# Regrouping TensorE's order in an attention kernel: paired weighted sums, shared PSUM rooms, three query buffers

**Profile.** One profiled execution on the slowest core, in us unless ns is written; L12 is line 12 of the kernel. 1 busy time (PEld: TensorE's weight loads), 2 busy tenths in 40 slices (PEclk: granted clock), 3 DMA queues, 4 the chain that ended last, 5 costly groups with the idle time before them and its releaser, 6 DMA issues.

```text
span 1152.7 us, 18587 instructions
## 1 busy us (share of the span) xinstructions
PE 1108.0 (96%) x5856; PEld 570.0 (49%) x5856; DVE 822.2 (71%) x1004; ACT 710.3 (62%) x1273; POOL 826.4 (72%) x261
## 2 busy tenths in 40 slices
PE   6999799999999999999999999999999999888995
PEld 5984444444444444444445444444444444226884
DVE  6989676868686867676868685868686767327875
ACT  4540466666666666666666666666666666654664
POOL 1342387979797979797978888888888888552443
PEclk9995699999999999999999999999999999989999
DMA  4130101010101010101010101010101010007541
GB/s 144 58 126 1 28 1 29 1 29 1 29 1 29 0 28 0 29 0 28 0 29 0 28 0 29 0 28 0 29 0 28 1 29 1 1 17 216 166 132 55
DMA packets 36461, 38.89 MB, mean 34 GB/s; under 512 B 5040, under 2 KB 22064, under 8 KB 36400
## 3 DMA queue, kind: packets, MB, share of 16 engines
q1 hardware_dynamic: 36400, 38.23, 11.5%
HBM read 12.78 MB, written 4.19 MB: 15 GB/s over the span
## 4 chain that ended last, share of the span: by engine, by line
PE 87%; DVE 4%; issue 4%; POOL 2%; ACT 1%; DMA 1%; SPq 0%; POOLq 0%; DVEq 0%; ACTq 0%
PE s_ps L886 26%; PE o_ps L895 21%; PE mx_ps L830 20%; PE mx_ps L812 9%; PE den_ps L906 8%; DVE max_part L650 3%; PE s_ps L802 1%; POOL chunk_sum L305 1%; PE mx_ps L886 1%; POOL o_t L478 1%; PE o_ps L802 1%; DMA x_in<-x 1%; POOL chunk_sum L300 0%; ACT probs L579 0%; DMA q_op<-neg_t 0%
## 5 line engine op out<-in xcount | busy, mean ns | idle before, releaser
L650 DVE TENSOR_REDUCE max_part<-mx_ps 128x1 f32<-128x1024 f32 x502 | 589.5, 1218 | 214.2 <-PE mx_ps L830 214.0
L585 ACT ACTIVATE probs<-s_ps 128x512 f32<-128x512 f32 x960 | 544.2, 597 | 283.3 <-PE s_ps L886 257.9
L300 POOL TENSOR_TENSOR chunk_sum<-probs 128x2048 f32<-128x2048 f32 x93 | 426.4, 4585 | 184.5 <-ACT probs L585 112.5
L886 PE MATMUL s_ps<-q_op,k_op 98*128 98x512 f32 x980 | 388.9, 438 | 9.3 <-ACT probs L579 5.2
L830 PE MATMUL mx_ps<-k_op,q_op 96*128 96x512 f32 x1004 | 321.0, 415 | 1.4 <-DVE rot_b L692 0.8
L886 PEld LDWEIGHTS s_ps<-q_op,k_op 98*128 98x128 f32 x980 | 174.0, 190 | 295.6 <-ACT probs L585 254.7
L305 POOL TENSOR_TENSOR chunk_sum<-chunk_sum,probs 128x2048 f32<-128x2048 f32 x62 | 284.6, 4591 | 9.0 <-POOL chunk_sum L300 7.1
L895 PE MATMUL o_ps<-probs,v_sb 128*32 128x512 f32 x2048 | 270.6, 606 | 1.4 <-ACT o_sb L551 1.2
L830 PEld LDWEIGHTS mx_ps<-k_op,q_op 96*128 96x128 f32 x1004 | 190.5, 196 | 65.5 <-DVE max_part L650 29.4
L906 PE MATMUL den_ps<-chunk_sum,ones 128*32 128x512 f32 x768 | 102.9, 609 | 2.4 <-POOL chunk_sum L305 2.4
L895 PEld LDWEIGHTS o_ps<-probs,v_sb 128*32 128x32 f32 x2048 | 41.2, 108 | 96.8 <-issue 61.6
(11 more groups left out here) (80 smaller groups left out, 742.3 us busy)
## 6 DMA issues: line engine op xcount, KB each, us to landing
q_op<-q_hi SPq DMA_DIRECT2D x128, 64.0 KB, 2.0
x_in<-x SPq DMA_DIRECT2D x16, 256.0 KB, 2.6
q_op<-q_lo SPq DMA_DIRECT2D x64, 64.0 KB, 2.0
att_t<-q_hi SPq DMA_DIRECT2D x16, 256.0 KB, 3.3
att_t<-q_lo SPq DMA_DIRECT2D x16, 256.0 KB, 3.4
xe_in<-x SPq DMA_DIRECT2D x16, 256.0 KB, 2.8
out<-o_t SPq DMA_DIRECT2D x16, 256.0 KB, 2.4
wqkv<-w_qkv_t SPq DMA_DIRECT2D x4, 288.0 KB, 4.4
```

What stands on the lines that cost most here:

```text
L300: first = on.tensor_tensor(at, probs[:, ring[0], :], probs[:, ring[1], :], ALU.add)
L585: nc.scalar.activation(probs[:, i % PRING, h * QB:(h + 1) * QB], s_ps[:, h % 2, :], ACT.Exp, scale=SCALE).then_inc(exp_done, 1)
L650: nc.vector.tensor_reduce(max_part[:, h * UT + u, keys:keys + 1], unit_room(g, k), AX.X, ALU.max).then_inc(mx_reduced, 1)
L886: nc.tensor.matmul(dst, k_op[:, c * P:(c + 1) * P], q_op[:, b, h, :], start=True, stop=True).then_inc(qk_done, 1)
```

**Starting point.**

| what | value |
|---|---|
| median of 3 runs | 1154.16 us (1152.76 to 1155.19) |
| the profiled execution | 1154.46 us, span 1152.7 us |
| TensorE busy | 1108.0 us, 96% |
| VectorE busy | 822.2 us, 71% |
| ScalarE busy | 710.3 us, 62% |
| GpSimd busy | 826.4 us, 72% |
| chain that ended last | TensorE 87%, VectorE 4%, issue 4%, GpSimd 2% |
| granted TensorE clock from 144 us to 964 us | 1.00 in every stretch read |

**Task.**

```python
# x: 1 x 2048 x 512
qkv = layernorm(x) @ w_attn.T
q, k, v = split(qkv, [512, 544])           # 16 heads of 32; one k, one v
q = q * cos + rotate(q) * sin              # the same for k
scores = einsum('bhqd,bkd->bhqk', q, k) * 32 ** -0.5
out = einsum('bhqk,bkd->bhqd', softmax(scores), v)
x = x + layernorm(out @ w_out.T)
w = weight * scale_weight[:, None]
x = x + layernorm(layernorm(x) @ w.T + bias)
```

**Modification.** STEPS becomes one string. Weighted sums stand in pairs, most with a denominator sum right behind them. A maximum unit is 512 keys wide and there are 64 of them in a group (the first group's stay 1,024 wide). The six PSUM rooms outside o_ps and den_ps become one tensor: three rooms of 512 for scores, three for maxima. Query operands have three buffers, filled two groups ahead. VectorE takes its reciprocals straight from den_ps, at fixed places among the units, and ScalarE's copy den_sb is gone. The feed-forward weight is loaded after the groups' DMA, scaled by GpSimd in the last group, and split on ScalarE after the last exponent.

```diff
-STEPS = ("wsstss", "uusswsusu", "swsusus", "wssuustsu",
-         "suswss", "uusstssw", "sswss", "uusswss",
-         "uusswsus", "uswsusus", "wsususs", "ustsususw",
-         "sususwus", "sususwsu", "sustssw", "sstssw")
+STEPS = ("uuwwtusususussuussus"
+         "uwwususususususususu"
+         "tuuuswwusuusussussus"
+         "wwtsusussuusussusu"
+         "wwusussuusussuussu"
+         "suwwtusussusuussus"
+         "uwuuuswtusususussussu"
+         "usususussuswwtss")
+LATE_TOTALS = 2
+TAKE_STEP = 2
+ROUND_STEP = 10
+INV_UNITS = (20, 24, 24, 24)
+FINISH_SUM = 2
...
-        q_op = sb("q_op", [AROWS, 2, HG, QB], F32R)
+        q_op = sb("q_op", [AROWS, QBUFS, HG, QB], F32R)
...
-        s_ps = psum("s_ps", [P, 2, QB])
-        mx_ps = psum("mx_ps", [P, 2, 2 * QB])
+        work_ps = psum("work_ps", [P, 2 * ROOMS, QB])
...
+        def unit_room(k):
+
+            return work_ps[:, ROOMS + (k + 1) % ROOMS, :]
+
+        def score_room(b, i):
+
+            return work_ps[:, (HG * KC * b + i) % ROOMS, :]
...
             def take(g):
 
                 act.wait_ge(pv_done, (g + 1) * KC)
                 wait(act, att_ready, 2 * g)
                 nc.scalar.activation(o_sb[:], o_ps[:], ACT.Copy).then_inc(o_taken, 1)
-                act.wait_ge(den_done, (g + 1) * SUMS)
-                nc.scalar.activation(den_sb[:], den_ps[:], ACT.Copy).then_inc(den_taken, 1)
...
-                nc.vector.reciprocal(rden[:, cols], den_sb[:, cols]).then_inc(den_inv, 1)
+                nc.vector.reciprocal(rden[:, cols], den_ps[:, cols]).then_inc(den_inv, 1)
...
+                else:
+                    if k >= ROOMS:
+                        pe.wait_ge(mx_reduced, units_before(g) + k - ROOMS + 1)
+                    elif k == 2:
+                        pe.wait_ge(neg_lo_taken, g)
+                    mm = nc.tensor.matmul(unit_room(k), q_tile, k_op[0:QROWS, keys * QB:(keys + 1) * QB],
                                           start=True, stop=True)
                 mm.then_inc(mx_done, 1)
...
+                    wait(pe, exp_done, HG * KC * g + i - ROOMS + 1)
+                    dst = score_room(b, i)
...
+                        if what == "s":
+                            if score == 0:
+                                pe.wait_ge(m_filled, 32 * (g + 1))
+                            scores(g, b, score)
+                            score += 1
...
+                    if more:
+                        turn_max(g + 1)
...
+            span(act, 1, 1, TURNS, turn)
+            act.wait_ge(scaled, KE)
+            split_hi(wffn_hi[:], wffn[:], wffn_split)
             take(NG - 1)
```

More of the change, by code:

```diff
@@ L12 @@
+import itertools
 from contextlib import ExitStack
@@ L46 @@
 PRING = 8
-MAXUNITS = HG * UT * KB // 2
+QBUFS = 3
+ROOMS = 3
+MAXUNITS = HG * UT * KB
+FIRST_UNITS = MAXUNITS // 2
 SUM_ENDS = [2, 5, 8, 11, 13, 15]
@@ L53 @@
 assert SUM_ENDS[-1] == KC - 1 and SUMS % 2 == 0
-STEPS = ("wsstss", "uusswsusu", "swsusus", "wssuustsu",
-         "suswss", "uusstssw", "sswss", "uusswss",
-         "uusswsus", "uswsusus", "wsususs", "ustsususw",
-         "sususwus", "sususwsu", "sustssw", "sstssw")
[L61 to L70, removed]
+STEPS = ("uuwwtusususussuussus"
+         "uwwususususussususu"
+         "tuuuswwusuusussussus"
[8 more added lines that the diff above has]
+INV_UNITS = (20, 24, 24, 24)
+INV_PARTS = len(INV_UNITS)
+FINISH_SUM = 2
+SPLIT_STEP = 8
+assert STEPS.count("s") == HG * KC and STEPS.count("u") == MAXUNITS
+assert STEPS.count("w") == KC and STEPS.count("t") == SUMS
 EARLY_UNITS = 2
@@ L191, in build @@
         lo_taken = sem("lo_taken")
-        q_filled = [[sem(f"q_filled{b}_{h}") for h in range(HG)] for b in range(2)]
+        q_filled = [[sem(f"q_filled{b}_{h}") for h in range(HG)] for b in range(QBUFS)]
         mx_done = sem("mx_done")
@@ L265, in sum_of, with is_group, wide_room, last_room @@
             return next(i for i, end in enumerate(SUM_ENDS) if c <= end)
+        def is_group(g, n):
+            return isinstance(g, int) and g == n
         def unit_at(g, k):
[L270 to L283, removed]
+            if is_group(g, 0):
+                half = FIRST_UNITS // 2
+                return k % half // UT, k % UT, k // half
+            return k // (UT * KB), k // KB % UT, k % KB
+        def wide_room(r):
+            first = (2, 4, 0)[r % ROOMS]
+            return work_ps[:, first:first + 2, :].rearrange("p b n -> p (b n)")
+        def unit_room(k):
+            return work_ps[:, ROOMS + (k + 1) % ROOMS, :]
+        def score_room(b, i):
+            return work_ps[:, (HG * KC * b + i) % ROOMS, :]
+        def last_room(r):
+            first = 2 * (r % ROOMS)
+            return work_ps[:, first:first + 2, :].rearrange("p b n -> p (b n)")
+        def units_before(g):
+            return 0 if is_group(g, 0) else FIRST_UNITS + MAXUNITS * (g - 1)
         def wait_sums(eng, g, i):
@@ L291, in wait_sums, with add_chunks @@
                 wait(eng, chunks_summed, g * SUMS + i + 1)
-        def add_chunks(eng, on, g, b, i, two, whole, triples):
+        def add_chunks(eng, on, g, i, two, whole, triples):
             start, end = SUM_STARTS[i], SUM_ENDS[i]
             at = chunk_sum[:, i % 2, :]
-            ring = [(b * KC + c) % PRING for c in range(start, end + 1)]
+            ring = [c % PRING for c in range(start, end + 1)]
             eng.wait_ge(exp_done, HG * (g * KC + start + 2))
@@ L309, in qkv_ps @@
         def qkv_ps(slot):
-            return mx_ps[:, slot, :].rearrange("p (b n) -> p b n", b=2)[:, :, 0:HH * D]
+            return work_ps[:, 2 + 2 * slot:4 + 2 * slot, 0:HH * D]
         def has(tile):
@@ L363, in _ @@
             fill(0, 0)
+            fill(1, 1)
             fill_max(0, 0)
             def turn(j):
-                for b in range(2):
-                    g = 2 * j + b
-                    if isinstance(g, int) and g == 0:
+                for b in range(QBUFS):
+                    g = QBUFS * j + b
+                    if is_group(g, NG):
+                        break
+                    wait(sp, qk_done, HG * KC * g)
+                    if is_group(g, 2):
                         sp.wait_ge(hi_taken, 2 * TILES)
                         sp.wait_ge(lo_taken, 2 * TILES)
[L372 to L378, removed]
+                    if not (isinstance(g, int) and g + 2 >= NG):
+                        fill(g + 2, (b + 2) % QBUFS)
+                    if not is_group(g, NG - 1):
+                        fill_max(g + 1, (b + 1) % QBUFS)
+            span(sp, 1, 2, TURNS, turn)
+            sp.dma_start(wffn[:], w_ffn_t.rearrange("(k p) n -> p k n", p=P)).then_inc(e_loaded, 16)
             sp.wait_ge(pv_done, NG * KC - TAIL)
@@ L442, in finish_lo, with scale @@
                                         ALU.subtract).then_inc(att_ready, 1)
+            def scale():
+                pool.wait_ge(e_loaded, 48)
+                for k in range(KE):
+                    nc.gpsimd.tensor_tensor(wffn[:, k, :], wffn[:, k, :], scale_b[:], ALU.mult).then_inc(scaled, 1)
             def turn(j):
-                for b in range(2):
-                    g = 2 * j + b
-                    mine = range(0, SUMS, 2 if isinstance(g, int) and g == NG - 1 else 1)
-                    triples = 0
-                    before = not (isinstance(g, int) and g == 0)
-                    for n, i in enumerate(mine):
-                        add_chunks(pool, nc.gpsimd, g, b, i, two_summed, chunks_summed, g * TRIPLES + triples)
+                for b in range(QBUFS):
+                    g = QBUFS * j + b
+                    if is_group(g, NG):
+                        break
+                    last = is_group(g, NG - 1)
+                    triples = 0
+                    for i in range(0, SUMS, 2 if last else 1):
+                        if i == FINISH_SUM and not is_group(g, 0):
+                            finish(g - 1)
+                        if i == FINISH_SUM + (2 if last else 1) and not is_group(g, 0):
+                            finish_lo(g - 1)
+                        add_chunks(pool, nc.gpsimd, g, i, two_summed, chunks_summed, g * TRIPLES + triples)
                         triples += SUM_ENDS[i] - SUM_STARTS[i] == 2
[L453 to L456, removed]
+                    if last:
+                        scale()
             pool.wait_ge(wout_split, 1)
@@ L461, in _ @@
             pool.wait_ge(q_turned, TILES)
-            span(pool, 1, 1, PAIRS, turn)
+            span(pool, 1, 1, TURNS, turn)
             def slots(j):
@@ L563, in turn @@
             def turn(j):
[L564 to L572, removed]
+                for b, c in itertools.product(range(QBUFS), range(KC)):
+                    g = QBUFS * j + b
+                    if is_group(g, NG):
+                        break
+                    last = is_group(g, NG - 1)
+                    before = not is_group(g, 0)
+                    n = g * KC + c
+                    if c == TAKE_STEP and before:
```

(146 more changed lines are left out.)

83 lines of the change are left out of this document (25 added, 58 removed).

**Outcome.** New time over old: 0.9671, so faster.

The kernel after the change takes 1116.41 us (median of 4 runs, 1115.68 to 1117.18) against 1154.68 us before: a ratio of 0.9671, 95% interval 0.9655 to 0.9688. The profiled spans are 1113.9 and 1152.7 us. One correction to the diff above: in the second string of the new STEPS there is one "u" too many; the string reads "uwwususususussususu".

What follows compares the result with a forecast made beforehand. TensorE was taken to bound the 16 groups: 3.7 us saved less 0.8 us returned, 2.9 us x 15 groups = 44 us, less about 2 us lost at the end. Predicted 1110 us, between 1088 and 1136.

Steps and rivals of the forecast that it cites:

- TensorE bounds the groups, and a join saves 0.34 us: TensorE in the 16 groups: 11 joins of sums save 3.7 us a group, from 56.8 to about 53 us.
- VectorE and the group's border give 0.8 us back: VectorE short of work during sum blocks and idle at the turning of the maxima: returns about 0.8 us a group.
- The forecast's terms for VectorE's work: VectorE per group: 64 reductions of 512 take 40 us; with four reciprocals of 0.93 us, some 44.5 us of 53.
- The strongest way to the other side: VectorE's waits at nine blocks and three reciprocals cost 5 us a group; time about 1170 us; chance of slower 0.12.
- About 2 us lost at the end: After the groups: the feed-forward weight's split now stands ahead of the last copy, losing about 2 us.

**Why the prediction was right.**

The main cause of the measured outcome, 1116.41 us after 1154.68 us, is that TensorE changes less often between full-width matmuls and sums of 32 columns, and that three PSUM rooms each for scores and maxima let it do so without starving ScalarE and VectorE. With the sums apart again and all else as after the change the kernel took 1163.08 us, so the joins are worth 46.7 us. With the joins and only two rooms each it took 1339.57 us.

**TensorE bounds the groups, and a join saves 0.34 us.** Right, with a size a little too large. The forecast was 11 joins and 3.7 us a group. With the sums apart a group took 57.5 us, with them joined 54.13 us: 3.35 us, or 0.30 us a join. A run of three took 2.71 us instead of 3.00 us, and the slow first matmul behind it (0.43 us instead of 0.24 us) came once. The Trainium skill, in "TensorEngine Tiling (Array Packing)", section "Key Properties", says that a change of tiling mode drains the engine. This trace agrees: in the groups read, the 0.19 us extra stand behind every run of narrow sums and nowhere inside one.

**VectorE and the group's border give 0.8 us back.** The size was nearly right. Undisturbed groups went from about 56.8 to 54.13 us, 2.7 us, where 2.9 us were forecast. The kernel with the sums apart shows the part given back by itself: without the joins a group of the new kernel is 0.7 us longer than one of the old. The reductions were as estimated (0.61 us each in a row, forecast 0.63 us). Inside a group, small waits of scores and units went up from about 1.1 to 1.85 us; that they are for free rooms is likely but not shown one by one. The border itself, which the forecast named beside VectorE, costs only some 0.2 us where no loop jumps. The forecast's terms for VectorE's work, 40 us of reductions and 3.7 us of reciprocals, add up to 44 us and not to the 44.5 us that it wrote; nothing hangs on the difference.

**The strongest way to the other side, 5 us a group of starved VectorE.** With three rooms it did not come: the waits grew by some 0.8 us a group, and only four of the ten runs are as long as two sums and a denominator (2.71 us). The danger was real, though. With two rooms each and all else as after the change, the kernel took 1339.57 us, groups took 67 to 72 us, and TensorE waited 0.61 us for an exponent and 0.70 us for a reduction behind a run. With the joins alone put into the kernel before, it took 1300.48 us. The forecast reckoned that a run of 2.9 us feeds VectorE for only 1.9 us with three rooms; what two would cost, it did not work out. So neither half of the change brings the gain alone: the joins without the rooms lose 12%, and everything but the joins loses 0.6%.

**About 2 us lost at the end.** The sign was wrong, by a step that was missing. The late feed-forward weight did cost: from the end of the last denominators to the output product that waits for the first normalised tile it took 8.8 us before (1039.46 to 1048.22 us) and 12.9 us after (995.9 to 1008.78 us), so 4.1 us rather than 2. The forecast named only ScalarE's split (1.92 us) ahead of the last copy. VectorE's half of the split (2.29 us) now stands ahead of the last reciprocals too, and the first half waits for GpSimd's scaling, which ends at 996.50 us, 0.6 us behind the denominators. VectorE's half:

```profile
998.47 2.29 DVE L657 TENSOR_TENSOR wffn_lo<-wffn,wffn_hi 128x2048 fp32r<-128x2048 f32 x1 [4.36 <-ACT wffn_hi L515]
```

But the last group, from its turn to the end of its denominators, went from 62.8 to 50.6 us. One cause is the order of GpSimd's work: it now multiplies the finished group ahead of its second sum of chunks, so that ScalarE no longer stops 5.79 us in its stream of exponents. With that one thing put back the last group took 56.0 us and the kernel 1123.76 us, 7.3 us more. So it explains 5.4 of the last group's 12.2 us; what brought the other 6.8 us stays open. The joins did not: with the sums apart the last group took 48.9 us. The forecast read only the steady groups and never looked at the last one.

**Not foreseen: the jumps of the loop.** The new loop takes three groups at a time, and the groups at its jumps took 57.05 to 58.10 us instead of 54.1. With only TensorE's loop written out straight the kernel got slower, 1124.23 us: VectorE then stood 3.12 us at its own jump, and behind it TensorE's granted clock was 0.57 for some 7 us. With all five engines straight it took 1109.80 us and all groups but one (55.6 us) were even; from the first to the last turn it took 815.1 us instead of 823.5 us, so the jumps cost 8.4 us.

The sum closes: 15 groups at 2.7 us less, 40.6 us, less 9.5 us that the three groups at the jumps took beyond the others, give the 31.2 us that the traces show; the last group's 12.2 us, less 4.1 us behind it and 0.6 us in the last stage, give 7.5 us against the 7.4 us shown. The forecast's own sum, 1154 less 44 plus 2, is 1112 us; it wrote 1110. The mechanism was right, but that the time came within 7 us has luck in it: two amounts that it did not have, the jumps and the last group, have opposite signs and nearly cancelled.

**What to carry to other kernels.**

Where narrow sums stand between full-width matmuls, read the matmul behind a sum against its like elsewhere: that difference, and what a lone sum takes beyond a joined one, times the runs that can be merged, is about the gain (here 0.34 us by the rows, 0.30 us measured). Before merging, compare the length of a merged run with what the buffers hold for each consumer, because a run that outlasts them turns the saving into waits; here third rooms were the difference between 3% faster and 16% slower. Look at the last iteration and at every loop's jump separately: here each was worth about a fifth of the gain (7.4 and 8.4 us of 38 us).

**What the runs showed of the hardware.**

A loop's jump back can stop each engine on its own: at the same place TensorE stood 1.60 and 1.17 us in the kernel after, and VectorE 3.12 us when only TensorE had no jump. In the kernel before, with two groups per pass, groups at a jump took only 0.2 to 0.5 us longer. There the q8 queue brought no packet between 344 and 934 us, while after the change it brought one about every 20 us and several in a row behind each jump. This queue brings TensorE's code: its packets fell from 56 to 43 when only TensorE's loop was written out straight, and those of q14 did not change. So TensorE's code for two groups stayed in place, and that for three was fetched again in every pass. Other engines did stop in the kernel before: at the jump into group 6 its chain has ScalarE standing still for 1.91 us, yet that group took 57.27 us where its neighbours took 56.8 us.

```profile
467.62 1.91 issue
469.52 0.06 ACTq L247
```

The Trainium skill, in "Runtime: NRT & Kernel Launch", section "Instruction fetch mechanics", says that a taken branch to code not at hand has to wait for a fetch. The even groups of the kernel written out straight agree with it; how much of the 3.12 us is fetch and how much the jump itself, no run here separates.

Removing one engine's stall can cost more than it saves. With only TensorE's loop written out straight the kernel took 1124.23 us instead of 1116.41 us. TensorE's pauses at the first jump then came in three pieces between other work (0.46, 0.62 and 1.20 us), and behind them the granted clock was 0.57 on average from 455 to 462 us (levels of 1.2 and 2.4 GHz mixed), where the kernel after the change had 1.00 after two pauses that together were longer (1.60 and 1.17 us). Why the clock fell in the one and not in the other, no run here shows.
